# A Flamingo block on Trainium2: the picked results returned as eight bf16 products over three exact parts, with the picked weights loaded second to fifth

## The chip, the cores and the metric

The kernel runs on one core of one Trainium2 chip. The time is that of one execution on the device, in microseconds (us), and the median over several executions is compared. TensorE is called PE in the profile, VectorE DVE, ScalarE ACT, GpSimd POOL and SyncE SP.

## The reference, cut to what matters

The input x is 8 blocks of 128 rows by 128 features. A gated cross attention is added to it, and to that a gated mixture of experts: one shared SwiGLU of width 512 and 16 routed ones of width 128, of which each row takes two.

```python
x = x + tanh(g_xattn) * attention(ctx, ctx, layernorm(x))
n = layernorm(x)
scores = sigmoid(n @ router_w)
top = top_k(scores + expert_bias, 2)
gates = one_hot(top).sum(-2) * scores
y = swiglu(n, shared) + sum_over_e(swiglu(n, routed[e]) * gates[..., e])
x = x + tanh(g_ffn) * y
```

## The kernel before, in words

Everything is float32 unless said otherwise, and all is written by hand: each engine has one list of instructions, in a fixed order, with waits on semaphores. The 8 blocks of 128 rows go in four pairs (G = 4), so most operations are 256 columns wide.

The rest of this section is about what stands behind the attention. The shared expert is cut into 16 chunks (0 to 15): `up` (L936, L937) makes two products of 256 columns into a bank of PSUM, ACT takes the silu of one (L485), DVE multiplies it by the other into `hid` (L716, `share(k)`), and `share_down` (L950) makes two products of 128 columns, which add up in banks 4 and 3 (SUM_BANK).

The routed experts are sorted by how many rows chose them. The two most wanted are "dense": all rows go through them, chunks 16 to 19 for the first (FIRST) and 20 to 23 for the second (SECOND), with `dense_up` and `dense_down` (L965). The rows that chose one of the others get one of 32 slots each, and the next four experts are "picked": the rows in the slots are gathered by products with one-hot tiles (`gather_picked`, L983), ACT copies them (L538), they are turned (L989), DVE spreads their gates (L689 to L692) and joins them (L697), and `pick_up` (L1003, L1008) makes the products with the four picked experts, each expert in one strip of 32 partitions. Then come ACT's silu of them (L542), `hide_picked` on DVE (L701), a turn on PE (`turn_pick_hid`, L1014), DVE's copy (L706), `pick_down` (L1019) and ACT's copy to `pick_y` (L546). `pick_y` has 128 rows, 32 slots for each of four experts. `return_picked` (L1028) makes one product for each block, the one-hot `slot_hotT` by `pick_y`, and adds it to what the shared expert left in banks 4 and 3. `slot_hotT` is the one-hot of the slots, repeated four times (once for each strip), made by POOL as bf16 (L430), turned on PE (`turn_slots`, L995) and copied to float32 by ACT (L534, `copy_slots`).

DVE ends the work: `add_first` (L727) adds the first dense expert to `acc`, `add_summed` (L736, 512 columns, twice) adds banks 4 and 3 with the gate, and `add_second` (L752) adds the second dense expert into `final`. SP and ACT store it. A program's branch behind that, for more picked rows than there are slots, isn't taken.

SP's list: the loads of x, the context and the shared weights, a wait for the list of experts, then six loads of 192 KB of the listed experts (L307, in the order 0 to 5; 0 and 1 are the dense ones), then the stores. `pick_up` waits for loads 2 to 5, `dense_up(n, g)` for load n.

The order of the work around the change is that of the calls at the end of each engine's list: L1127 to L1155 for PE, L537 to L548 for ACT, L814 to L837 for DVE, L413 to L431 for POOL. PE's is, from line 1131:

```python
turn_slots(0); dense_up(0, 0); pick_up(); turn_slots(1); share_down(15)
dense_up(0, 1); turn_pick_hid(); dense_down(0, 0); pick_down()
dense_up(0, 2); dense_down(0, 1); return_picked()
dense_up(0, 3); dense_up(1, 0); dense_down(0, 2); dense_up(1, 1)
```

Among POOL's constants (L393 to L404, early in the kernel) is `slot_ident`, the sum of the four strips of the identity, 128 by 32; behind them stands `inverse_deviation2(1)` (L362), a step of the second layernorm.

Of the kernel before, what the change touches and what calls it, by code (L numbers as in the profile page):

```python
# [13 lines left out]
P = 128  # L14


def flamingo_block(
# [23 lines left out]
    SLOTS = 32  # L41
    LISTED = DENSE + STRIPS
# [15 lines left out]
    with ExitStack() as stack:  # L58
# [86 lines left out]
        slot_hot_bf = sb("slot_hot_bf", [P, B, STRIPS, SLOTS], BF16)  # L145
# [15 lines left out]
        slot_hotT = sb("slot_hotT", [P, B, P])  # L161
# [95 lines left out]
        pick_y_ready = sem("pick_y_ready")  # L257
        slot_hot_turned = sem("slot_hot_turned")
# [39 lines left out]
        def _(sp):  # L298
# [14 lines left out]
            for i in range(LISTED):  # L313
                load_expert(i, listed[i])
# [21 lines left out]
        def _(pool):  # L336
# [60 lines left out]
            for i in range(2, STRIPS):  # L397
                pool.wait_ge(pick_consts_ready, 2 + i)
                pool.tensor_tensor(slot_ident[:, :], slot_ident[:, :], ident[:, i * SLOTS:(i + 1) * SLOTS], ALU.add)\
                    .then_inc(pick_consts_ready, 1)  # L400
            pool.memset(over_weight[:, 0:DENSE], -1.0).then_inc(pick_consts_ready, 1)
# [27 lines left out]
            for t in range(2):  # L429
                pool.tensor_copy(slot_hot_bf[:, 4 * t:4 * t + 4, :, :],  # L430
                                 slot_hot[:, 4 * t:4 * t + 4, None, :].to_broadcast([P, 4, STRIPS, SLOTS])).then_inc(slot_hot_bf_ready, 1)  # L431

        @block.scalar
        def _(act):
# [97 lines left out]
            def copy_slots(t):  # L532
                act.wait_ge(slot_hot_turned, t + 1)
                nc.scalar.copy(slot_hotT[:, 4 * t:4 * t + 4, :].rearrange("p b s -> p (b s)"), bank[TURN_BANK[t]][:, :])\  # L534
# [5 lines left out]
            silu(FIRST)  # L540
            act.wait_ge(pick_up_done, 1)
            nc.scalar.activation(pick_silu[:, :], pick_bank[:, 0:P], ACT.Silu).then_inc(pick_silu_ready, 1)  # L542
            copy_slots(1)
            silu(FIRST + 1)
            act.wait_ge(pick_y_done, 1)
            nc.scalar.copy(pick_y[:, :], pick_bank[:, 0:D]).then_inc(pick_y_ready, 1)  # L546
            for k in range(FIRST + 2, CHUNKS):
                silu(k)  # L548
# [12 lines left out]
        def _(dve):  # L561
# [145 lines left out]

            def gate_dense():
# [10 lines left out]
            def add_first(g):  # L719
                k = FIRST + g  # L720
                dve.wait_ge(down_done, k + 1)
                if g >= 2:
                    dve.wait_ge(sum_added, 2)
                for i in range(2):
                    b = 2 * g + i
                    base = x2 if g < 2 else acc
                    nc.vector.scalar_tensor_tensor(acc[:, b, :], bank[Y_BANK[k - FIRST]][:, i * D:(i + 1) * D], dense_gate[:, b:b + 1], base[:, b, :],  # L727
                                                   ALU.mult, ALU.add).then_inc(acc_ready, 1)

            def add_summed(t):  # L730

                dve.wait_ge(pick_returned, 1)
                if t == 0:
                    dve.wait_ge(acc_ready, 4)
                base = (acc, x2)[t]
                nc.vector.scalar_tensor_tensor(acc[:, 4 * t:4 * t + 4, :].rearrange("p b d -> p (b d)"), bank[SUM_BANK[t]][:, :], tanh_g[:, 1:2],  # L736
                                               base[:, 4 * t:4 * t + 4, :].rearrange("p b d -> p (b d)"), ALU.mult, ALU.add).then_inc(sum_added, 1)

            def add_second(g):
                k = SECOND + g  # L740
                if g < 2:
                    dve.wait_ge(sum_added, 1)
                else:
                    dve.wait_ge(acc_ready, 2 * (g + 1))
# [73 lines left out]
            share(FIRST)  # L818
            hide_picked()
            copy_pick_hid()  # L820
            share(FIRST + 1)
            count_pairs()
            add_first(0)
            share(FIRST + 2)
            add_first(1)
            add_summed(0)
            add_summed(1)
            share(FIRST + 3)
            share(SECOND)
            add_first(2)  # L830
            share(SECOND + 1)
            add_first(3)
# [29 lines left out]
        def _(pe):  # L862
# [128 lines left out]
            def turn_slots(t):  # L991

                pe.wait_ge(slot_hot_bf_ready, t + 1)
                for i in range(4):
                    last = nc.tensor.matmul(bank[TURN_BANK[t]][:, i * P:(i + 1) * P],  # L995
# [26 lines left out]

            def return_picked():

                pe.wait_ge(pick_y_ready, 1)
                pe.wait_ge(slot_hotT_ready, 2)
                for b in range(B):
                    last = nc.tensor.matmul(bank[SUM_BANK[b // 4]][:, (b % 4) * P:(b % 4 + 1) * P], slot_hotT[:, b, :], pick_y[:, :],  # L1028
# [104 lines left out]
            pick_up()  # L1133
# [3 lines left out]
            turn_pick_hid()  # L1137
            pe.wait_ge(slot_hotT_ready, 2)
            dense_down(0, 0)
            pick_down()  # L1140
            dense_up(0, 2)
            dense_down(0, 1)
            return_picked()
            dense_up(0, 3)
            dense_up(1, 0)
            dense_down(0, 2)
            dense_up(1, 1)
            dense_down(0, 3)
# [65 lines left out]
```

## Time and profile before

| what | us |
|---|---|
| median of 3 runs | 62.55 |
| lowest and highest of them | 61.9 and 62.68 |
| the profiled execution | 61.95 |
| its span, first to last instruction | 60.2 |
| PE busy in it | 54.4 (90%) |
| DVE busy | 38.9 (65%) |
| ACT busy | 24.3 (40%) |
| POOL busy | 21.8 (36%) |

All times of rows are counted from the start of the span. The profiled execution's own time is 1.75 us above its span. A duration in a row runs from an instruction's start to its end; the next one of the same engine may start before that end, so what an instruction costs its engine is the distance between starts.

### The profile page before, as it was taken

What the parts mean: (1) busy time and instruction counts of PE and PEld (TensorE: products, weight loads), DVE (VectorE), ACT (ScalarE), POOL (GpSimd) and SP (SyncE); (2) the same over time, 40 slices, a digit from 0 to 9 for tenths busy, and PEclk for the clock granted to TensorE, in tenths of its full rate; (3) what the DMA queues carried; (4) which work ended last, traced back from release to release, by engine and by line L of the source; (5) the groups of instructions that cost most, each with busy time, mean ns of one, the idle gap of its engine ahead of it and who ended that gap; (6) DMA issues with size and microseconds to landing.
All of it is one profiled execution on the core that took longest, in us unless ns stands there. A gap on an engine that the chain in (4) does not pass through costs nothing.

```text
span 60.2 us, 1231 instructions
## 1 busy us (share of the span) xinstructions
PE 54.4 (90%) x370; PEld 45.6 (76%) x370; DVE 38.9 (65%) x165; ACT 24.3 (40%) x72; POOL 21.8 (36%) x51
## 2 busy tenths in 40 slices
PE   4995999999999999999999999999399999999900
PEld 1363598797989899986799998879187998999600
DVE  0038989999893979222289898736225758777850
ACT  0532738868898242255522222244252402223100
POOL 4404069989929969940020534340000000000000
PEclk9999999999999999999999999999999999999999
DMA  0699991000000000000000001687100000000354
GB/s 0 153 281 263 320 371 61 0 0 0 0 16 0 0 0 0 0 0 5 0 0 0 0 0 40 229 261 208 62 0 0 0 11 0 0 0 0 92 143 120
DMA packets 4695, 3.97 MB, mean 66 GB/s; under 512 B 336, under 2 KB 4560, under 8 KB 4688
## 3 DMA queue, kind: packets, MB, share of 16 engines
q1 hardware_dynamic: 4112, 3.47, 18.3%
q10 hardware_dynamic: 576, 0.41, 2.7%
q8 instruction: 3, 0.05, 0.4%
q14 instruction: 4, 0.03, 0.2%
HBM read 3.36 MB, written 0.52 MB: 65 GB/s over the span
## 4 chain that ended last, share of the span: by engine, by line
PE 53%; DVE 14%; DMA 14%; SPq 10%; issue 4%; ACT 1%; DVEq 0%
PE bank L936 14%; PE bank L937 14%; DMA x_sb<-in_x_dram 8%; PE bank L950 8%; DMA tile_w<-in_routed_w_dram 6%; SPq L307 5%; PE bank L965 4%; PE bank L1028 3%; DVE xn L589 3%; DVE stats L573 2%; PE bank L908 2%; DVE final L752 2%; SPq L301 2%; SPq L310 2%; SPq L300 2%
## 5 line engine op out<-in xcount | busy, mean ns | idle before, releaser
L485 ACT ACTIVATE silu_t<-bank 128x256 f32<-128x256 f32 x24 | 9.2, 385 | 20.2 <-PE bank L937 18.8
L716 DVE TENSOR_TENSOR hid<-silu_t,bank 128x256 f32<-128x256 f32 x24 | 10.0, 419 | 8.7 <-ACT silu_t L485 5.5
L950 PEld LDWEIGHTS bank<-shared_sb,hid 128*128 128x128 f32 x64 | 9.2, 191 | 1.3 <-issue 0.4
L950 PE MATMUL bank<-shared_sb,hid 128*128 128x128 f32 x64 | 10.1, 281 | 0.0
L936 PE MATMUL bank<-x2nT,shared_sb 128*128 128x256 f32 x32 | 9.6, 383 | 0.0
L937 PE MATMUL bank<-x2nT,shared_sb 128*128 128x256 f32 x32 | 9.5, 379 | 0.0
L937 PEld LDWEIGHTS bank<-x2nT,shared_sb 128*128 128x128 f32 x32 | 6.1, 190 | 0.8
L965 PEld LDWEIGHTS bank<-tile_w,hid 128*128 128x128 f32 x32 | 4.5, 191 | 0.6 <-DVE hid L716 0.2
L936 PE MATMUL bank<-x2nT,tile_w 128*128 128x256 f32 x16 | 4.9, 390 | 0.0
L936 PEld LDWEIGHTS bank<-x2nT,shared_sb 128*128 128x128 f32 x32 | 4.8, 191 | 0.1
L367 POOL TENSOR_SCALAR x2g<-x,mean_var,rstd 128x128 f32<-128x128 f32 x6 | 4.7, 799 | 0.3
L965 PE MATMUL bank<-tile_w,hid 128*128 128x128 f32 x32 | 4.8, 278 | 0.0
L937 PE MATMUL bank<-x2nT,tile_w 128*128 128x256 f32 x16 | 4.8, 379 | 0.0
L352 POOL TENSOR_TENSOR rstd<-var_eps,neg_half 128x2 f32<-128x2 f32 x4 | 2.8, 702 | 5.3 <-DVE var_eps L580 5.2
L573 DVE BATCH_NORM_STATS2 stats<-x_sb 128x6 f32<-128x128 f32 x8 | 1.9, 284 | 4.3 <-DMA x_sb<-in_x_dram 4.3
L867 PE MATMUL bank<-const-bfloat16-1.0 128*128 128x512 bf16 x8 | 3.5, 612 | 0.8 <-PEq L1186 0.8
L460 ACT ACTIVATE probs<-bank,neg_max 128x128 f32<-128x128 f32 x8 | 2.9, 367 | 1.6 <-DVE neg_max L606 1.6
L362 POOL TENSOR_TENSOR rstd<-var_eps,neg_half 128x2 f32<-128x2 f32 x4 | 2.9, 716 | 1.6 <-DVE var_eps L580 1.6
L937 PEld LDWEIGHTS bank<-x2nT,tile_w 128*128 128x128 f32 x16 | 3.0, 190 | 0.4
L883 PE MATMUL bank<-ctxT,kq 128*128 128x256 f32 x8 | 2.5, 393 | 0.6 <-DVE kq L762 0.6
L373 POOL TENSOR_TENSOR xb<-x_sb,bias_rows 128x256 f32<-128x256 f32 x4 | 2.9, 732 | 0.0
L867 PEld LDWEIGHTS bank<-const-bfloat16-1.0 128*128 128x128 bf16 x8 | 1.0, 136 | 2.5 <-issue 2.5
(146 smaller groups left out, 98.5 us busy)
## 6 DMA issues: line engine op xcount, KB each, us to landing
tile_w<-in_routed_w_dram SPq DMA_DIRECT2D x6, 192.0 KB, 3.3
shared_sb<-in_shared_w_dram SPq DMA_DIRECT2D x1, 768.0 KB, 6.5
out_dram<-final SPq DMA_DIRECT2D x3, 128.0 KB, 1.9
x_sb<-in_x_dram SPq DMA_DIRECT2D x2, 128.0 KB, 4.0
ctx_sb<-in_ctx_dram SPq DMA_DIRECT2D x2, 128.0 KB, 4.0
x_sb<-in_x_dram SPq DMA_DIRECT2D x1, 256.0 KB, 4.9
ctx_sb<-in_ctx_dram SPq DMA_DIRECT2D x1, 256.0 KB, 5.2
params<-in_attn_params_dram ACTq DMA_DIRECT2D x1, 201.0 KB, 2.8
```

The costliest lines, as they stand in the source:

```text
L307: sp.dma_start(tile_w[:, i, :], routed_w[bass.ds(e, 1), :, :].rearrange("e p f -> (e p) f")).then_inc(w_loaded[i], 16)
L362: pool.tensor_tensor(rstd[:, 1, twos(g)], var_eps[:, 1, twos(g)], neg_half[:, :], ALU.pow).then_inc(rstd2_ready, 1)
L367: pool.tensor_scalar(x2g[:, b, 0:D], x2[:, b, :], mean_var[:, 1, b, 0:1], rstd[:, 1, b:b + 1], ALU.subtract, ALU.mult).then_inc(x2n_ready[ ...
L373: pool.tensor_tensor(xb[:, twos(g), :], x_sb[:, twos(g), :], bias_rows[:, None, :].to_broadcast([P, 2, D]), ALU.add)\
L485: nc.scalar.activation(silu_t[:, k % 3, :], bank[UP_BANK[k % 3]][:, 0:256], ACT.Silu).then_inc(silu_ready, 1)
L573: nc.vector.bn_stats(stats[:, n, b, :], src[:, b, :]).then_inc(stats_step, 1)
L716: nc.vector.tensor_tensor(hid[:, k % 3, :], silu_t[:, k % 3, :], bank[UP_BANK[k % 3]][:, 256:512], ALU.mult)\
L867: nc.tensor.matmul(bank[spare][:, :], ones[:, 0:P], ones, start=True, stop=True)
L936: nc.tensor.matmul(dst[:, 0:256], w1, x2nT[:, twos(g), :], start=True, stop=True)
L937: nc.tensor.matmul(dst[:, 256:512], w2, x2nT[:, twos(g), :], start=True, stop=True).then_inc(up_done, 1)
L950: last = nc.tensor.matmul(dst[:, c * P:(c + 1) * P], hid[:, k % 3, i * P:(i + 1) * P], w3s[:, j, :], start=(j == 0 and c == 0), stop=(j == ...
L965: last = nc.tensor.matmul(dst[:, i * D:(i + 1) * D], hid[:, k % 3, i * P:(i + 1) * P], tile_w[:, n, 2 * P:3 * P], start=True, stop=True)
```

## The change

The four experts' strips of `pick_y` are first added into 32 rows by one float32 product with `slot_sum` (the sum of the identity's strips, in three copies), so that each row of the sum comes out three times, in 96 rows. These are split into three bf16 parts that add up to the float32 value: ACT copies all 96 rows to bf16 (the first part), DVE subtracts it (`y_rest`), POOL writes the middle 32 rows of the rest as bf16 (the second part), and DVE takes the last 32 rows of it, rounds them and subtracts (the third). The way back is then eight bf16 products of the one-hot, now 96 rows in bf16, with these parts. `return_picked` moves from behind `dense_down(0, 1)` to behind `dense_up(1, 1)`, `pick_up` behind `dense_up(0, 1)`, `pick_down` behind `dense_down(0, 1)`. The loads of experts 2 to 5 go ahead of that of expert 1. The calls of DVE and ACT follow, and `add_summed` comes behind all of `add_first`. The diff, without the declarations:

```diff
--- before.py
+++ after.py
@@ -39,6 +39,8 @@
     DENSE = TOP
     STRIPS = 4
     SLOTS = 32
+    PARTS = 3
+    ROWS = PARTS * SLOTS
     LISTED = DENSE + STRIPS
     SHARED = G * HJ
     FIRST = SHARED
@@ -142,7 +144,7 @@
         running = sb("running", [P, B], BF16)
         slot = sb("slot", [P, B])
         slot_hot = sb("slot_hot", [P, B, SLOTS])
-        slot_hot_bf = sb("slot_hot_bf", [P, B, STRIPS, SLOTS], BF16)
+        slot_hot_bf = sb("slot_hot_bf", [P, B, PARTS, SLOTS], BF16)
         key_total = sb("key_total", [P, 8], I32)
         over_part = sb("over_part", [P, 8])
         over_sum = sb("over_sum", [P, 1])
@@ -158,7 +160,11 @@
         pick_hid = sb("pick_hid", [P, P])
         pick_hidT = sb("pick_hidT", [P, P])
         pick_y = sb("pick_y", [P, D])
-        slot_hotT = sb("slot_hotT", [P, B, P])
+        slot_sum = sb("slot_sum", [P, PARTS, SLOTS])
+        y_rest = sb("y_rest", [ROWS, D])
+        y_second = sb("y_second", [ROWS, D], BF16)
+        y_parts = sb("y_parts", [ROWS, D], BF16)
+        slot_hotT = sb("slot_hotT", [ROWS, B, P], BF16)
         unlisted = sb("unlisted", [P, E])
         late = sb("late", [P, B])
         left = sb("left", [P, B, E])
@@ -310,7 +323,7 @@
             _, listed = nc.values_load_multi_w_load_instructions(
                 listed_expert[0:1, :], engines=[mybir.EngineType.SP], min_val=0, max_val=E - 1,
                 skip_runtime_bounds_check_because="four bits")
-            for i in range(LISTED):
+            for i in (0, *range(DENSE, LISTED), *range(1, DENSE)):
                 load_expert(i, listed[i])
 
             for g in range(G - 1):
@@ -398,6 +411,8 @@
                 pool.wait_ge(pick_consts_ready, 2 + i)
                 pool.tensor_tensor(slot_ident[:, :], slot_ident[:, :], ident[:, i * SLOTS:(i + 1) * SLOTS], ALU.add)\
                     .then_inc(pick_consts_ready, 1)
+            pool.wait_ge(pick_consts_ready, 2 + STRIPS)
+            pool.tensor_copy(slot_sum[:, :, :], slot_ident[:, None, :].to_broadcast([P, PARTS, SLOTS])).then_inc(slot_sum_ready, 1)
             pool.memset(over_weight[:, 0:DENSE], -1.0).then_inc(pick_consts_ready, 1)
             pool.memset(over_weight[:, DENSE:8], 0.0).then_inc(pick_consts_ready, 1)
             pool.wait_ge(pick_consts_ready, 4 + STRIPS)
@@ -428,7 +443,9 @@
             pool.wait_ge(slot_hot_ready, 1)
             for t in range(2):
                 pool.tensor_copy(slot_hot_bf[:, 4 * t:4 * t + 4, :, :],
-                                 slot_hot[:, 4 * t:4 * t + 4, None, :].to_broadcast([P, 4, STRIPS, SLOTS])).then_inc(slot_hot_bf_ready, 1)
+                                 slot_hot[:, 4 * t:4 * t + 4, None, :].to_broadcast([P, 4, PARTS, SLOTS])).then_inc(slot_hot_bf_ready, 1)
+            pool.wait_ge(y_rest_ready, 1)
+            pool.tensor_copy(y_parts[SLOTS:2 * SLOTS, :], y_rest[SLOTS:2 * SLOTS, :]).then_inc(y_middle_ready, 1)
 
         @block.scalar
         def _(act):
@@ -531,20 +548,24 @@
                 silu(k)
             def copy_slots(t):
                 act.wait_ge(slot_hot_turned, t + 1)
-                nc.scalar.copy(slot_hotT[:, 4 * t:4 * t + 4, :].rearrange("p b s -> p (b s)"), bank[TURN_BANK[t]][:, :])\
+                nc.scalar.copy(slot_hotT[:, 4 * t:4 * t + 4, :].rearrange("p b s -> p (b s)"), bank[TURN_BANK[t]][0:ROWS, :])\
                     .then_inc(slot_hotT_ready, 1)
 
             act.wait_ge(picked_done, 1)
             nc.scalar.copy(picked[:, :], pick_bank[:, 0:D + E]).then_inc(picked_ready, 1)
             copy_slots(0)
             silu(FIRST)
+            copy_slots(1)
+            silu(FIRST + 1)
             act.wait_ge(pick_up_done, 1)
             nc.scalar.activation(pick_silu[:, :], pick_bank[:, 0:P], ACT.Silu).then_inc(pick_silu_ready, 1)
-            copy_slots(1)
-            silu(FIRST + 1)
+            silu(FIRST + 2)
             act.wait_ge(pick_y_done, 1)
             nc.scalar.copy(pick_y[:, :], pick_bank[:, 0:D]).then_inc(pick_y_ready, 1)
-            for k in range(FIRST + 2, CHUNKS):
+            silu(FIRST + 3)
+            act.wait_ge(y_summed, 1)
+            nc.scalar.copy(y_parts[:, :], pick_bank[0:ROWS, 0:D]).then_inc(y_first_ready, 1)
+            for k in range(SECOND, CHUNKS):
                 silu(k)
 
             act.wait_ge(final_ready[G - 1], 1)
@@ -705,6 +726,16 @@
                 dve.wait_ge(pick_hid_turned, 1)
                 nc.vector.tensor_copy(pick_hidT[:, :], pick_bank[:, 0:P]).then_inc(pick_hidT_ready, 1)
 
+            def part_picked():
+
+                dve.wait_ge(y_first_ready, 1)
+                nc.vector.tensor_tensor(y_rest[:, :], pick_bank[0:ROWS, 0:D], y_parts[:, :], ALU.subtract).then_inc(y_rest_ready, 1)
+                dve.wait_ge(y_rest_ready, 1)
+                nc.vector.tensor_copy(y_second[2 * SLOTS:ROWS, :], y_rest[2 * SLOTS:ROWS, :]).then_inc(y_second_ready, 1)
+                dve.wait_ge(y_second_ready, 1)
+                nc.vector.tensor_tensor(y_parts[2 * SLOTS:ROWS, :], y_rest[2 * SLOTS:ROWS, :], y_second[2 * SLOTS:ROWS, :], ALU.subtract)\
+                    .then_inc(y_last_ready, 1)
+
             def gate_dense():
                 dve.wait_ge(dense_part_ready, DENSE)
                 step(nc.vector.reduce_sum(dense_gate[:, :], dense_part[:, :, :, :].rearrange("p i b e -> p (i b) e"), AX))
@@ -719,29 +750,21 @@
             def add_first(g):
                 k = FIRST + g
                 dve.wait_ge(down_done, k + 1)
-                if g >= 2:
-                    dve.wait_ge(sum_added, 2)
                 for i in range(2):
                     b = 2 * g + i
-                    base = x2 if g < 2 else acc
-                    nc.vector.scalar_tensor_tensor(acc[:, b, :], bank[Y_BANK[k - FIRST]][:, i * D:(i + 1) * D], dense_gate[:, b:b + 1], base[:, b, :],
+                    nc.vector.scalar_tensor_tensor(acc[:, b, :], bank[Y_BANK[k - FIRST]][:, i * D:(i + 1) * D], dense_gate[:, b:b + 1], x2[:, b, :],
                                                    ALU.mult, ALU.add).then_inc(acc_ready, 1)
 
             def add_summed(t):
 
                 dve.wait_ge(pick_returned, 1)
-                if t == 0:
-                    dve.wait_ge(acc_ready, 4)
-                base = (acc, x2)[t]
+                dve.wait_ge(acc_ready, 4 * (t + 1))
                 nc.vector.scalar_tensor_tensor(acc[:, 4 * t:4 * t + 4, :].rearrange("p b d -> p (b d)"), bank[SUM_BANK[t]][:, :], tanh_g[:, 1:2],
-                                               base[:, 4 * t:4 * t + 4, :].rearrange("p b d -> p (b d)"), ALU.mult, ALU.add).then_inc(sum_added, 1)
+                                               acc[:, 4 * t:4 * t + 4, :].rearrange("p b d -> p (b d)"), ALU.mult, ALU.add).then_inc(sum_added, 1)
 
             def add_second(g):
                 k = SECOND + g
-                if g < 2:
-                    dve.wait_ge(sum_added, 1)
-                else:
-                    dve.wait_ge(acc_ready, 2 * (g + 1))
+                dve.wait_ge(sum_added, g // 2 + 1)
                 for i in range(2):
                     b = 2 * g + i
                     if b == B - 2:
@@ -816,20 +839,21 @@
             spread_picked()
             join_picked()
             share(FIRST)
+            count_pairs()
+            share(FIRST + 1)
             hide_picked()
+            add_first(0)
             copy_pick_hid()
-            share(FIRST + 1)
-            count_pairs()
-            add_first(0)
             share(FIRST + 2)
             add_first(1)
+            share(FIRST + 3)
+            part_picked()
+            add_first(2)
+            share(SECOND)
+            add_first(3)
+            share(SECOND + 1)
             add_summed(0)
             add_summed(1)
-            share(FIRST + 3)
-            share(SECOND)
-            add_first(2)
-            share(SECOND + 1)
-            add_first(3)
             share(SECOND + 2)
             add_second(0)
             share(SECOND + 3)
@@ -992,7 +1016,7 @@
 
                 pe.wait_ge(slot_hot_bf_ready, t + 1)
                 for i in range(4):
-                    last = nc.tensor.matmul(bank[TURN_BANK[t]][:, i * P:(i + 1) * P],
+                    last = nc.tensor.matmul(bank[TURN_BANK[t]][0:ROWS, i * P:(i + 1) * P],
                                             slot_hot_bf[:, 4 * t + i, :, :].rearrange("p r s -> p (r s)"), ident_bf[:, :], start=True, stop=True)
                 last.then_inc(slot_hot_turned, 1)
 
@@ -1020,12 +1044,20 @@
                                             tile_w[:, DENSE + r, 2 * P:3 * P], start=True, stop=True, tile_position=(0, SLOTS * r))
                 last.then_inc(pick_y_done, 1)
 
+            def sum_picked():
+
+                pe.wait_ge(slot_sum_ready, 1)
+                pe.wait_ge(pick_y_ready, 1)
+                nc.tensor.matmul(pick_bank[0:ROWS, 0:D], slot_sum[:, :, :].rearrange("p c s -> p (c s)"), pick_y[:, :],
+                                 start=True, stop=True).then_inc(y_summed, 1)
+
             def return_picked():
 
-                pe.wait_ge(pick_y_ready, 1)
+                pe.wait_ge(y_middle_ready, 1)
+                pe.wait_ge(y_last_ready, 1)
                 pe.wait_ge(slot_hotT_ready, 2)
                 for b in range(B):
-                    last = nc.tensor.matmul(bank[SUM_BANK[b // 4]][:, (b % 4) * P:(b % 4 + 1) * P], slot_hotT[:, b, :], pick_y[:, :],
+                    last = nc.tensor.matmul(bank[SUM_BANK[b // 4]][:, (b % 4) * P:(b % 4 + 1) * P], slot_hotT[:, b, :], y_parts[:, :],
                                             start=False, stop=True, skip_group_check=True)
                 last.then_inc(pick_returned, 1)
 
@@ -1130,27 +1162,27 @@
             turn_picked()
             turn_slots(0)
             dense_up(0, 0)
-            pick_up()
             turn_slots(1)
             share_down(15)
             dense_up(0, 1)
-            turn_pick_hid()
+            pick_up()
             pe.wait_ge(slot_hotT_ready, 2)
             dense_down(0, 0)
+            dense_up(0, 2)
+            turn_pick_hid()
+            dense_down(0, 1)
             pick_down()
-            dense_up(0, 2)
-            dense_down(0, 1)
+            dense_up(0, 3)
+            sum_picked()
+            dense_down(0, 2)
+            dense_up(1, 0)
+            dense_down(0, 3)
+            dense_up(1, 1)
             return_picked()
-            dense_up(0, 3)
-            dense_up(1, 0)
-            dense_down(0, 2)
-            dense_up(1, 1)
-            dense_down(0, 3)
             dense_up(1, 2)
             dense_down(1, 0)
             dense_up(1, 3)
             dense_down(1, 1)
-            pe.wait_ge(pick_y_ready, 1)
             dense_down(1, 2)
             dense_down(1, 3)
```

## Rows read from the trace of the kernel before

**Rows 1.** Busy time by stretches: us, then each engine's busy time, PEclk, DMA.

```profile
42.00:44.00 2.00, 1.02 (x14) 0.53 (x13) 0.42 (x1) 0.38 (x1) 0.00 (x0) 1.00 0.17 62
```

**Rows 2.** The chain that ended last, 34 to 60.3 us: start us, us, what.

```profile
39.30 0.33 SPq L307
...
39.82 3.38 DMA tile_w<-in_routed_w_dram
...
55.57 0.40 ACT silu_t L485
...
55.99 0.05 DVE hid L716
...
57.71 0.26 DVE final L752
```

**Rows 3.** Timeline of PE from 35 us: start us, us, line, operation.

```profile
42.08 0.28 PE L1003 MATMUL bank<-ones_mat,pick_spread 128*128 128x1 f32 x2
43.33 0.64 PE L1008 MATMUL bank<-tile_w,pickedT 128*32 128x256 f32 x8 [0.98 <-DMA tile_w<-in_routed_w_dram]
43.90 0.40 PE L995 MATMUL bank<-ident_bf,slot_hot_bf 128*128 128x128 bf16 x4
44.14 0.66 PE L950 MATMUL bank<-shared_sb,hid 128*128 128x128 f32 x4
44.64 0.60 PE L936 MATMUL bank<-x2nT,tile_w 128*128 128x256 f32 x2
...
45.50 0.27 PE L1014 MATMUL bank<-ident,pick_hid 128*128 128x128 f32 x1
...
46.16 0.42 PE L1019 MATMUL bank<-tile_w,pick_hidT 128*32 128x128 f32 x8
46.51 0.70 PE L936 MATMUL bank<-x2nT,tile_w 128*128 128x256 f32 x2
...
47.48 0.61 PE L965 MATMUL bank<-tile_w,hid 128*128 128x128 f32 x4
47.93 1.95 PE L1028 MATMUL bank<-pick_y,slot_hotT 128*128 128x128 f32 x16
49.71 0.60 PE L936 MATMUL bank<-x2nT,tile_w 128*128 128x256 f32 x2
...
54.51 0.60 PE L936 MATMUL bank<-x2nT,tile_w 128*128 128x256 f32 x2
```

**Rows 4.** Line 307, the loads of the listed experts: issue to landing.

```profile
DMA to landing us min/median/max: 2.4/3.3/3.4
```

**Rows 5.** Line 995, bf16 products of the slots' turning: duration ns min/median/max, starts.

```profile
L995 PEld LDWEIGHTS bank<-ident_bf,slot_hot_bf x8: 95/98/98, 40.8 to 44.0; 128*128 128x128 bf16 x8
L995 PE MATMUL bank<-ident_bf,slot_hot_bf x8: 219/219/229, 40.9 to 44.1; 128*128 128x128 bf16 x8
```

**Rows 6.** Timeline of ACT, 36 to 60.3 us.

```profile
44.03 0.28 ACT L542 ACTIVATE pick_silu<-bank 128x128 f32<-128x128 f32 x1 [1.37 <-PE bank L1008]
...
46.65 0.27 ACT L546 COPY pick_y<-bank 128x128 f32<-128x128 f32 x1 [0.56 <-PE bank L1019]
```

**Rows 7.** Timeline of DVE, 33 to 60.3 us.

```profile
40.99 0.22 DVE L691 TENSOR_REDUCE pick_gate<-pick_part 128x4 f32<-128x64 f32 x1
...
45.81 0.29 DVE L706 COPY pick_hidT<-bank 128x128 f32<-128x128 f32 x1 [1.12 <-PE bank L1014]
46.12 0.42 DVE L716 TENSOR_TENSOR hid<-silu_t,bank 128x256 f32<-128x256 f32 x1
...
49.91 0.75 DVE L736 SCALAR_TENSOR_TENSOR acc<-bank,tanh_g,acc 128x512 f32<-128x512 f32 x1 [0.87 <-PE bank L1028]
...
56.33 1.64 DVE L752 SCALAR_TENSOR_TENSOR final<-bank,dense_gate,acc 128x128 f32<-128x128 f32 x6
```

**Rows 8.** Timeline of POOL, 12 to 60.3 us.

```profile
15.62 0.28 POOL L393 CAST ident_bf<-ident 128x128 bf16<-128x128 f32 x1
...
18.09 0.73 POOL L362 TENSOR_TENSOR rstd<-var_eps,neg_half 128x2 f32<-128x2 f32 x1 [0.96 <-DVE var_eps L580]
```

More of the change, by code:

```diff
@@ L257, in flamingo_block @@
         pick_y_ready = sem("pick_y_ready")
+        slot_sum_ready = sem("slot_sum_ready")
+        y_summed = sem("y_summed")
+        y_first_ready = sem("y_first_ready")
+        y_rest_ready = sem("y_rest_ready")
+        y_middle_ready = sem("y_middle_ready")
+        y_second_ready = sem("y_second_ready")
+        y_last_ready = sem("y_last_ready")
         slot_hot_turned = sem("slot_hot_turned")
```

## The prediction

> **What bounds the kernel now.** I read the stretches first, then the chain, then PE's list, and last what PE waits for.
>
> From 34 to 56 us PE is busy in every stretch of 2 us but one: between 42 and 44 it has 1.02 us of work, at a granted clock of 1.00 [rows 1]. The timeline names the hole: 0.98 us, ended by the DMA of the experts' weights, ahead of the first product of `pick_up` [rows 3]. The chain that ended last runs through this: six issues on SP, the fifth at 39.30, the sixth at 39.82 with 3.38 us to its landing, then PE without a break to 55.55, ACT's silu of the last chunk (55.57), DVE's product (55.99) and the last additions, the last of them at 57.71 for 0.26 us [rows 2]. So from 43.2 us on PE's list is the bound, and behind it a fixed tail: chunk 23's ups start at 54.51, ACT takes them 1.06 us later, DVE 0.42 later, and six additions in 1.64 us end at 57.97 [rows 2, 3, 7]. What shortens PE's list ahead of 54.51 shortens the time, as long as DVE keeps up.
>
> **What is taken off PE's list.** Two things.
>
> *The way back.* `return_picked` is 16 instructions, 47.93 to 49.71: 1.78 us, or 0.111 each (a float32 product is two instructions) [rows 3]. The bf16 products of the slots' turning have the same shape, 128 rows of columns by 128. Four of them take 0.24 us of the list (43.90 to 44.14); from the other side, four span 0.40 and one alone 0.219, so they follow each other by 0.06 [rows 3, 5]. Eight: 0.46 us. Saved: 1.32.
>
> *The wait.* The product ahead of it starts at 42.08, two instructions of 0.11, so PE is ready for the weights at 42.30 and starts at 43.33: 1.03 us lost [rows 3]. After the change the four picked tiles are issues two to five. The fifth goes out at 39.30, and landing takes 2.4 to 3.4 us [rows 2, 4], so they are there by 42.7 at the latest; issue six, now the second dense expert, lands at 43.2 and is wanted at 48.5. And `pick_up` itself comes later, behind `turn_slots(1)` (0.24), `share_down(15)` (44.14 to 44.64, 0.50) and `dense_up(0, 1)` (44.64 to 45.50, 0.86) [rows 3]: 42.08 + 1.60 = 43.68. Even the sixth landing would do. The whole wait goes, and the margin to the fifth landing is 1.0 us. Saved: 1.03.
>
> **What is added to PE's list.** `sum_picked` is one float32 product, two instructions of 0.111: 0.22 us. Changes between narrow and full products cost a little (a pair of ups takes 0.97 behind `pick_down`, 46.51 to 47.48, against 0.86 elsewhere [rows 3]); I count 0.05 for their new order. Net: 1.32 + 1.03 - 0.22 - 0.05 = 2.08 us.
>
> **Does a new wait come in?** I walked PE's new list with these distances: `pick_up` 43.68, `dense_down(0,0)` 44.45, `dense_up(0,2)` 44.95, turn 45.81, `dense_down(0,1)` 45.92, `pick_down` 46.47, `dense_up(0,3)` 46.82, `sum_picked` 47.79, `dense_down(0,2)` 48.01, `dense_up(1,0)` 48.46, `dense_down(0,3)` 49.32, `dense_up(1,1)` 49.77, `return_picked` 50.63, `dense_up(1,2)` 51.09, `dense_down(1,0)` 51.96, `dense_up(1,3)` 52.41. The last started at 54.51 before: 2.10 earlier.
>
> - Turn of the picked hidden rows: ACT's silu came 0.70 behind L1008's start and took 0.28 (43.33 to 44.03) [rows 3, 6], so 44.6 to 44.9 now; DVE's product, at most the 0.42 of one of 256 columns [rows 7], makes it ready at 45.3. PE comes at 45.81: margin 0.5.
> - `pick_down`: the turn at 45.50 let `pick_down` start at 46.16, DVE's copy of 0.29 between [rows 3, 7]: 0.66. Now 45.81 + 0.66 = 46.47, just when PE comes. Margin 0, the tightest place. I take no wait.
> - `sum_picked`: `pick_y` began 0.49 behind `pick_down` and took 0.27 [rows 3, 6]: ready at 47.25, PE comes at 47.79.
> - The three parts: the sum is in PSUM 0.4 behind 47.79, at 48.2, but ACT has chunk 19's silu first (48.0 to 48.4). Its copy ends at 48.7. No row has these DVE steps. The nearest are the copy of 128 columns from PSUM (0.29) for the subtraction, with one second operand more, and the reduction of 64 columns behind its own wait (0.22) for the two steps on 32 partitions [rows 7]. I take 0.30 + 0.25 + 0.25 = 0.80; the lower bound is three at 0.22, 0.66; the upper one three at the 0.42 of a product of 256 columns, 1.3. POOL's cast runs beside DVE's last two; the nearest is the 0.28 of the identity's cast of 128 by 128 [rows 8], with both queues' waits 0.4. Ready at 49.5. PE wants them at 50.63: margin 1.1, since `return_picked` has been moved behind three more ups and downs. Nothing else is left in POOL's list, so nobody waits behind that cast.
> - DVE: this is the part that can bite. `add_first(2)` ends at 50.1, chunk 20 at 50.4, `add_first(3)` at 51.0, and chunk 21 waits for ACT until 51.24. So the parts may cost 0.26 more before anyone feels it. Then chunk 21 (0.34), `add_summed` twice (0.67 from start to start, 49.91 at 0.75 long [rows 7]), chunk 22, two additions (0.27 each, six take 1.64 [rows 7]) make DVE ready for chunk 23 at 53.8. Its silu is ready at 52.41 + 1.06 + 0.42 = 53.89. Margin 0.1. Then the tail of 1.98 us ends at 55.87, 2.10 ahead of 57.97.
>
> `count_pairs` (four small steps, 0.9 at the 0.22 of L691 each [rows 7]) now stands ahead of chunk 17. DVE is through with chunk 16 at 43.1 and would wait for chunk 17's silu till 44.3 (ups at 42.82, 1.06 and 0.42): hidden, with 0.3 to spare; uncovered it would cost at most its 0.9. POOL's new copy into `slot_sum` (at most some 0.3, by the same cast) lies ahead of `inverse_deviation2(1)`, before which POOL sat idle for 0.96 us till 18.09 [rows 8]: hidden; without this cover 0.3. The narrower `slot_hot_bf` and the bf16 `slot_hotT` make POOL's and ACT's copies no longer; both had been done well ahead of PE's wants. I count 0 for each.
>
> Against the 61.95 of the profiled execution the sum is 61.95 - 2.08 = 59.87. The runs' median is 62.55, though, and executions lie from 61.9 to 62.68; the middle between the profiled execution and the median is 62.25, and I subtract there: **60.2 us**. By the median alone it would be 60.5.
>
> **A rule that speaks against the change.** The turning's rows show bf16 products of 128 columns 0.06 us apart, each with weights of its own that load in 0.098 beside the one before [rows 5]. The Trainium skill, page TensorE: Matmul & The Clock Gate, section Back-to-back issue gap, gives some 81 ns a product for a stream of weight load and matmul pairs at 128 columns, and 56 only for one without loads. By that rule the eight would take 0.65 rather than 0.46. The same page (Weight-path perf modes) has the fast weight load only for 128 non-float32 columns; the turning's weights are now 96 columns wide, and at its P / 1.2 ns each loads in an estimated 80 ns. With both the time would be about 0.4 higher, 60.6. The row is of this kernel and decides for the way back; for the 96 columns it is only near, so the rule stays a rival, below.
>
> **The rivals.**
>
> *A. DVE becomes the bound (15%).* Three steps are new in its list and `add_summed` comes between chunks 21 and 22. For it: the margin of 0.1 ahead of chunk 23. Against it: 0.26 of slack ahead of that, and each step is small. At the upper bound of 1.3 the steps are 0.5 over, less 0.26 and 0.1; with dearer waits between the steps, 0.15 to 0.7: about 60.6.
>
> *B. PE waits in the picked chain (13%).* `pick_down` has no margin, and DVE's `add_first(0)` (0.6) now stands ahead of the copy that it needs. If that runs late, or the silu of the picked rows queues behind chunk 17's, PE stands for 0.3 to 0.6: about 60.7.
>
> *C. The bf16 products follow each other more slowly (10%).* Eight on the way back and eight narrower turnings; the dear end is float32's 0.111 against 0.06: 16 x 0.05 = 0.8. So 60.6 to 61.0. That the way back does not speed up at all, as if it still issued 16 instructions, would cost 1.3: 61.5.
>
> *D. The wait for weights does not go (8%).* If the picked tiles land together whatever their order, or the loads are slower by more than 1.0 us, then the hole only moves. Gain 1.05: 61.2. Against it: the landings of 2.4 to 3.4 us [rows 4].
>
> *E. Slower (4%): the granted clock.* It was 1.00 even in the stretch with a hole of 0.98 us [rows 1], which is 2.4 GHz. Should it fall to 1.2 GHz behind 42 us, each us of PE's list takes two. The list from 42.3 to 52.4 is 10 us long, so the gain of 2.08 is eaten once it has been low for over 2.1 us' worth of work, and the kernel is measurably slower from 3.3 on: 63.8 or more. Nothing in the rows speaks for it; PE idles less than before.
>
> **How the numbers follow.** The forecast has 50%, its own spread 59.7 to 60.7 from the two bases. A measurement of this kernel can tell about 2% from no change, 1.25 us. A, B and C end mostly under 61.0, D and the dear end of C within 2%. Faster by over 2%: 0.49 + 0.14 + 0.12 + 0.09 + 0.02 = 0.86. Same: 0.10. Slower: 0.04. The range goes from 59.5 (the cheap bounds of the DVE steps don't help PE, so only the base's spread and a few tenths) to 61.3, which takes in A, B, C's rows and D's middle.
>
> **What would show it.** In the profile after: no idle time on PE ended by a DMA behind 40 us, and L1008's start near 43.7; eight bf16 instructions on the way back spanning about 0.65 with the last one's length; their start near 50.6, the parts ready a us earlier; chunk 23's ups near 52.4 and the span near 58.1. Wrong would be: an idle stretch of DVE filled up and ACT's silu of chunk 23 waiting on nobody while DVE is late (A), a wait ahead of `pick_down` or the turn (B), bf16 products 0.08 or more apart (C), a wait for weights (D), or a granted clock under 1.00 (E). The prediction is wrong altogether if PE's list is shorter by 2 us and the end does not follow.

## The result and the profile after

The changed kernel takes 59.93 us in the median (59.65 to 60.45, 4 runs), against 62.61 (61.9 to 62.87, 4 runs) before: a ratio of 0.9618, with a 95% interval of 0.9495 to 0.974. The ratios here and below compare only executions within 1.5% of the fastest of their kernel, so they are not the quotients of the medians. The forecast was 60.2, within 59.5 to 61.3. The profiled execution took 59.71 us, its span is 57.9.

PE's timeline of the changed kernel, the rows that answer to those of before [rows 3]:

```profile
40.68 0.39 PE L1019 MATMUL bank<-ident_bf,slot_hot_bf 128*96 128x128 bf16 x4
40.90 0.65 PE L960 MATMUL bank<-x2nT,tile_w 128*128 128x256 f32 x2
...
43.41 0.28 PE L1027 MATMUL bank<-ones_mat,pick_spread 128*128 128x1 f32 x2
43.62 0.64 PE L1032 MATMUL bank<-tile_w,pickedT 128*32 128x256 f32 x8
44.19 0.71 PE L989 MATMUL bank<-tile_w,hid 128*128 128x128 f32 x4
...
45.60 0.27 PE L1038 MATMUL bank<-ident,pick_hid 128*128 128x128 f32 x1
45.71 0.61 PE L989 MATMUL bank<-tile_w,hid 128*128 128x128 f32 x4
46.26 0.42 PE L1043 MATMUL bank<-tile_w,pick_hidT 128*32 128x128 f32 x8
...
47.58 0.38 PE L1051 MATMUL bank<-pick_y,slot_sum 128*96 128x128 f32 x2
47.80 0.61 PE L989 MATMUL bank<-tile_w,hid 128*128 128x128 f32 x4
...
50.42 0.61 PE L1060 MATMUL bank<-y_parts,slot_hotT 96*128 96x128 bf16 x8
50.87 0.65 PE L960 MATMUL bank<-x2nT,tile_w 128*128 128x256 f32 x2
...
52.23 0.60 PE L960 MATMUL bank<-x2nT,tile_w 128*128 128x256 f32 x2
```

No row of PE in this stretch shows idle time ahead of it. The picked products start 0.21 behind the small product ahead of them (43.41 to 43.62), where it was 1.25 (42.08 to 43.33). The way back takes 0.45 (50.42 to 50.87) where it took 1.78, and the sum 0.22. The second dense expert's last ups start at 52.23, 2.28 ahead of the 54.51 of before.

Not all of that is the change. The first turning of slots starts at 40.68 here, and its row before is:

```profile
40.94 0.39 PE L995 MATMUL bank<-ident_bf,slot_hot_bf 128*128 128x128 bf16 x4
```

That lies ahead of everything that was moved on PE. The 0.26 us between the two need no change of the kernel: b_load_order_only below, which is the kernel before in all but the order of the loads, has its first turning at 40.63. So from here on I measure from the first turning. To the last ups it was 13.57 and is 11.55, 2.02 less. To the end of the last addition it was 17.03 (57.97) and is 15.01.

DVE's timeline of the changed kernel, from chunk 19 on:

```profile
48.20 0.42 DVE L747 TENSOR_TENSOR hid<-silu_t,bank 128x256 f32<-128x256 f32 x1 [1.04 <-ACT silu_t L502]
48.53 0.28 DVE L732 TENSOR_TENSOR y_rest<-bank,y_parts 96x128 f32<-96x128 f32 x1
48.85 0.22 DVE L734 CAST y_second<-y_rest 32x128 bf16<-32x128 f32 x1
49.10 0.28 DVE L736 TENSOR_TENSOR y_parts<-y_rest,y_second 32x128 bf16<-32x128 f32 x1
49.42 0.61 DVE L755 SCALAR_TENSOR_TENSOR acc<-bank,dense_gate,x 128x128 f32<-128x128 f32 x2
49.95 0.41 DVE L747 TENSOR_TENSOR hid<-silu_t,bank 128x256 f32<-128x256 f32 x1
50.27 0.60 DVE L755 SCALAR_TENSOR_TENSOR acc<-bank,dense_gate,x 128x128 f32<-128x128 f32 x2
51.04 0.42 DVE L747 TENSOR_TENSOR hid<-silu_t,bank 128x256 f32<-128x256 f32 x1 [0.16 <-ACT silu_t L502]
51.38 1.40 DVE L762 SCALAR_TENSOR_TENSOR acc<-bank,tanh_g,acc 128x512 f32<-128x512 f32 x2
52.70 0.41 DVE L747 TENSOR_TENSOR hid<-silu_t,bank 128x256 f32<-128x256 f32 x1
53.02 0.60 DVE L775 SCALAR_TENSOR_TENSOR final<-bank,dense_gate,acc 128x128 f32<-128x128 f32 x2
53.72 0.42 DVE L747 TENSOR_TENSOR hid<-silu_t,bank 128x256 f32<-128x256 f32 x1
54.05 1.64 DVE L775 SCALAR_TENSOR_TENSOR final<-bank,dense_gate,acc 128x128 f32<-128x128 f32 x6
```

These rows show how little room is left. The three steps of the parts take 0.89 of the list (48.53 to 49.42). Two additions take 0.52 of it where the product behind them needn't wait (51.37 to 51.89 in e_parts_dearer), so DVE could have taken chunk 21 at 50.79 and took it at 51.04, and chunk 23 at 53.54 and took it at 53.72: 0.25 and 0.18 us are all the slack behind chunk 19. The tail of six additions is the 1.64 of before [rows 7].

POOL and the loads, one row each, from POOL's timeline and from the answer on the loads' line:

```profile
48.88 0.34 POOL L448 CAST y_parts<-y_rest 32x128 bf16<-32x128 f32 x1 [9.49 <-DVE y_rest L732]
```

```profile
DMA to landing us min/median/max: 2.7/4.2/4.7
```

The cast is done at 49.22 and the third part at 49.38; the way back starts at 50.42.

### The profile page after: what moved, and what is told of

Same layout as the page of the kernel before. It is cut to its first block, busy times and chain, and to the rows that moved or that the text cites. A ratio compares the mean times of both kernels' runs of the same rounds, so it can differ in the third digit from the quotient of the medians.

```text
span 57.9 us, 1224 instructions
## 1 busy us (share of the span) xinstructions
PE 53.5 (92%) x364; PEld 44.9 (78%) x364; DVE 39.3 (68%) x168; ACT 24.2 (42%) x73; POOL 22.1 (38%) x53
## 4 chain that ended last, share of the span: by engine, by line
PE 68%; DVE 18%; DMA 6%; issue 2%; ACT 1%; DVEq 0%
PE bank L960 19%; PE bank L961 18%; PE bank L974 13%; DMA x_sb<-in_x_dram 6%; PE bank L989 4%; DVE stats L594 4%; DVE xn L610 4%; PE bank L932 2%; DVE final L775 2%; DVE mean_var L598 2%; DVE var_eps L601 2%; PE bank L938 2%; PE bank L912 1%; PE bank L925 1%; PE bank L1007 1%
```

## The experiments

Ends are given as the distance from the first turning of slots to the end of the last addition in each kernel's profile: 17.03 before, 15.01 changed.

In the code cuts, `...` marks lines left out.

**The loads.** Only the order of the loads, once taken out of the changed kernel and once put into the one before.

```diff
 # a_old_load_order: changed kernel
-            for i in (0, *range(DENSE, LISTED), *range(1, DENSE)):
+            for i in range(LISTED):
 # b_load_order_only: kernel before
-            for i in range(LISTED):
+            for i in (0, *range(DENSE, LISTED), *range(1, DENSE)):
```

> The changed kernel with the loads back in the order 0 to 5. Theory (the new order of PE's list alone removes the wait): the sixth landing, near 43.3 us in the changed kernel's profile, is ahead of pick_up's start at 43.6, so no wait for weights and the time of the changed kernel, 59.9 to 60.0 us, within 0.2. Rival (the order of the loads is needed): a wait of 0.3 to 0.6 us on a DMA at the picked products and 60.3 us or more.

> The kernel before with only the loads of experts 2 to 5 put ahead of expert 1. Theory: the picked products wait for the fifth landing in place of the sixth, some 0.5 us earlier, so the wait of 0.98 falls to about 0.5 and the profile's span to about 59.7 from 60.2. Rival (the six tiles land together, whatever their order): the wait stays near 1.0 and the time at 62.6.

The first: 60.01 us median, 15.02 (40.59 to 55.61). PE's timeline of a_old_load_order has no wait:

```profile
43.33 0.28 PE L1027 MATMUL bank<-ones_mat,pick_spread 128*128 128x1 f32 x2
43.53 0.64 PE L1032 MATMUL bank<-tile_w,pickedT 128*32 128x256 f32 x8
```

Its sixth load went out at 38.7 and landed 4.4 later, at 43.1, 0.4 ahead of the picked products. This isn't the luck of one execution: in each of the nine profiles here with `pick_up` in its late place, the last of the six landings comes 0.3 to 1.1 us ahead of the picked products. The order of the loads is not needed once `pick_up` stands later. The second: 62.16 against 62.02 of the kernel before beside it, ratio 1.0019 (0.9961 to 1.0078), no difference that the clock can tell. Its trace still shows one, smaller than expected. PE's timeline of b_load_order_only:

```profile
41.77 0.28 PE L1003 MATMUL bank<-ones_mat,pick_spread 128*128 128x1 f32 x2
42.73 0.64 PE L1008 MATMUL bank<-tile_w,pickedT 128*32 128x256 f32 x8 [0.68 <-DMA tile_w<-in_routed_w_dram]
```

The wait is 0.68 where it was 0.98, and the distance to the end 16.74, 0.29 less. The tiles do land one after another (the fifth at 42.6, the sixth at 43.1), so the rival falls, but the gain is 0.3, not 0.5. In this kernel the second issue held SP for 1.43 us (before, the third did, for 1.24): counted from the first turning the fifth load went out 0.2 later than before, and that is about the missing part.

**The way back in float32, in the late place.** The sum, the parts and the bf16 products are out (ACT's copy and POOL's cast of the parts too), the one-hot is again repeated four times, and the order of PE's list otherwise stays.

```diff
 # c_float32_way_back: changed kernel
-        slot_hotT = sb("slot_hotT", [ROWS, B, P], BF16)
+        slot_hotT = sb("slot_hotT", [P, B, P])
...
-            part_picked()
...
-                pe.wait_ge(y_middle_ready, 1)
-                pe.wait_ge(y_last_ready, 1)
+                pe.wait_ge(pick_y_ready, 1)
                 for b in range(B):
-                    last = nc.tensor.matmul(bank[SUM_BANK[b // 4]][:, (b % 4) * P:(b % 4 + 1) * P], slot_hotT[:, b, :], y_parts[:, :],
+                    last = nc.tensor.matmul(bank[SUM_BANK[b // 4]][:, (b % 4) * P:(b % 4 + 1) * P], slot_hotT[:, b, :], pick_y[:, :],
...
-            sum_picked()
```

> The changed kernel with the way back in float32, in its new late place: no sum product, no parts, sixteen instructions by pick_y. Theory: PE's list grows by 1.78 - 0.45 - 0.22 = 1.1 us, and the end with it: span 59.0, time about 61.0. Rival (DVE is as much the bound, and the way back is half hidden behind it): the end moves by 0.5 or less.

60.84 us (60.61 to 60.89), ratio to before 0.9854 (0.9787 to 0.9922); the end is at 16.08 (40.61 to 56.69), 1.07 later than in the changed kernel. PE's timeline of c_float32_way_back:

```profile
50.13 1.95 PE L1054 MATMUL bank<-pick_y,slot_hotT 128*128 128x128 f32 x16
51.92 0.60 PE L955 MATMUL bank<-x2nT,tile_w 128*128 128x256 f32 x2
```

1.79 for the sixteen. This kernel is also the other half of the change alone: the new order, and with it the end of the wait, without the bf16. It gains 0.95 of the 2.02 (17.03 to 16.08), the bf16 products with their sum 1.07.

**The parts left out.** The second and third parts are gone, and the way back adds the first part three times over.

```diff
 # d_first_part_only: changed kernel
-            pool.wait_ge(y_rest_ready, 1)
-            pool.tensor_copy(y_parts[SLOTS:2 * SLOTS, :], y_rest[SLOTS:2 * SLOTS, :]).then_inc(y_middle_ready, 1)
...
-            part_picked()
...
-                pe.wait_ge(y_middle_ready, 1)
-                pe.wait_ge(y_last_ready, 1)
+                pe.wait_ge(y_first_ready, 1)
```

> The changed kernel without the second and third parts: DVE's three steps and POOL's cast are gone, and the way back adds the first part three times. PE's list is untouched. Theory (the steps are hidden): the end does not move, within 0.1 us of span. Rival (DVE has become the bound and the parts cost time): 0.3 to 0.8 us less.

59.76 us (59.58 to 59.84) and 15.02 (40.64 to 55.66): nothing moved. Where they stand in the changed kernel, the three DVE steps and the POOL cast cost no time.

**The parts made dearer.** Four more subtractions among them, into a tile that nobody reads.

```diff
 # e_parts_dearer: changed kernel, in part_picked
                 dve.wait_ge(y_second_ready, 1)
+                for i in range(4):
+                    nc.vector.tensor_tensor(y_extra[:, i, :], y_rest[:, :], y_rest[:, :], ALU.subtract)
...
```

> The changed kernel with four more subtractions of 96 by 128 on DVE among the parts, whose results nobody reads, at about 0.21 us each: 0.84 in all. Theory: DVE waits 0.16 ahead of chunk 21 and 0.13 ahead of chunk 23 in the changed kernel, so 0.29 is swallowed and the end comes 0.5 to 0.6 later: span 58.4 to 58.5. Rival (PE alone is the bound, DVE has room): no more than 0.1 later.

60.28 us median, end at 15.48 (40.87 to 56.35), 0.47 later. DVE's timeline of e_parts_dearer:

```profile
49.30 0.89 DVE L738 TENSOR_TENSOR y_extra<-y_rest 96x128 f32<-96x128 f32 x4
50.20 0.28 DVE L739 TENSOR_TENSOR y_parts<-y_rest,y_second 32x128 bf16<-32x128 f32 x1
...
51.37 0.60 DVE L758 SCALAR_TENSOR_TENSOR acc<-bank,dense_gate,x 128x128 f32<-128x128 f32 x2
51.89 0.41 DVE L750 TENSOR_TENSOR hid<-silu_t,bank 128x256 f32<-128x256 f32 x1
...
54.39 0.41 DVE L750 TENSOR_TENSOR hid<-silu_t,bank 128x256 f32<-128x256 f32 x1
54.72 1.63 DVE L778 SCALAR_TENSOR_TENSOR final<-bank,dense_gate,acc 128x128 f32<-128x128 f32 x6
```

The four subtractions hold DVE's list for 0.90 (49.30 to 50.20), so 0.90 went in and 0.47 came out: 0.43 was swallowed, not 0.29. The slack of the two waits counted by starts is 0.25 + 0.18 = 0.43, and that fits. The expectation had added idle times, as in the bracket of chunk 21's row. They count from the end of the instruction before, which lies some 0.08 behind the moment when the next one could have started (50.87 against 50.79 there). PE did not wait for the parts (they were ready at 50.48, it came at 50.62); the delay went through DVE alone, which here has no pause left behind chunk 19. So in the changed kernel DVE is 0.4 us short of being the bound.

**The way back early.** Its call stands behind `dense_down(0, 2)`.

```diff
 # f_early_return: changed kernel, PE's list
             dense_down(0, 2)
+            return_picked()
             dense_up(1, 0)
             dense_down(0, 3)
             dense_up(1, 1)
-            return_picked()
```

> The changed kernel with the way back right behind dense_down(0, 2), at 48.2 us on PE's list. Theory: the parts are ready at 49.4, so PE stands there for about 1.2 us, and the end comes later by about that: span 59.1. Rival (PE's own order makes the wait good, or the parts are ready sooner than the last DVE step shows): a wait under 0.6.

61.42 us (61.32 to 61.48), 1.5 above the changed kernel; the runs of the kernel before beside it lay from 60.92 to 63.46, and the ratio to them is 1.0032 (0.9999 to 1.0064), so the clock shows no gain left. The trace is clearer. PE's timeline of f_early_return, and behind it four rows of DVE's:

```profile
48.10 0.61 PE L989 MATMUL bank<-tile_w,hid 128*128 128x128 f32 x4
49.79 0.61 PE L1060 MATMUL bank<-y_parts,slot_hotT 96*128 96x128 bf16 x8 [1.07 <-POOL y_parts L448]
50.23 0.65 PE L960 MATMUL bank<-x2nT,tile_w 128*128 128x256 f32 x2
```

```profile
49.40 0.28 DVE L736 TENSOR_TENSOR y_parts<-y_rest,y_second 32x128 bf16<-32x128 f32 x1
...
53.08 0.42 DVE L747 TENSOR_TENSOR hid<-silu_t,bank 128x256 f32<-128x256 f32 x1 [0.37 <-ACT silu_t L502]
...
55.58 0.41 DVE L747 TENSOR_TENSOR hid<-silu_t,bank 128x256 f32<-128x256 f32 x1
55.91 1.64 DVE L775 SCALAR_TENSOR_TENSOR final<-bank,dense_gate,acc 128x128 f32<-128x128 f32 x6
```

The four instructions ahead need 0.44, so PE could have gone on at 48.54 and goes on at 49.79: 1.25 lost. The releaser is put down to POOL; DVE's third part, which PE waits for as well, began at 49.40 and was 0.28 long, so it ended at 49.68. The end is at 16.57 (40.98 to 57.55), 1.56 later, where about 1.2 was expected. The rest is DVE's. Its work from chunk 21 to chunk 23, with `add_summed` in it, takes 2.50 (53.08 to 55.58). PE starts the ups of these two chunks 2.68 apart in the changed kernel (49.55 to 52.23), because the way back lies between them, and only 2.18 apart here (51.59 to 53.77). So chunk 23 starts at 55.58 on DVE though its silu has ended at 55.21. PE lost 1.25, DVE another 0.3.

**Two attempts to use what is left.** Chunk 23's ups ahead of `dense_down(1, 0)`, and `dense_down(1, 1)` ahead of chunk 23's ups.

```diff
 # g_last_up_earlier: changed kernel, PE's list, then DVE's
-            dense_down(1, 0)
             dense_up(1, 3)
+            dense_down(1, 0)
             dense_down(1, 1)
...
-            add_second(0)
             share(SECOND + 3)
+            add_second(0)
...
 # h_second_down_earlier: changed kernel, PE's list, then DVE's
             dense_down(1, 0)
+            dense_down(1, 1)
             dense_up(1, 3)
-            dense_down(1, 1)
...
             add_second(0)
+            add_second(1)
             share(SECOND + 3)
...
```

> The changed kernel with the last ups ahead of dense_down(1, 0) on PE, and on DVE chunk 23's product ahead of the first two of the last additions. Theory (DVE is as full as PE in the last 5 us): chunk 23's hidden rows come 0.4 earlier, but eight additions instead of six stand behind them, and the end moves by less than 0.2 us either way. Rival (PE's list alone sets the end): 0.4 us less, 59.5.

> The changed kernel with dense_down(1, 1) ahead of the last ups on PE, and on DVE the additions of the second pair of blocks ahead of chunk 23's product. Theory (DVE's six additions are the tail, and there are 0.16 us of idle time ahead of chunk 23): the last silu comes 0.44 later, chunk 23's product likewise, but only four additions stand behind it; the end comes 0.1 us earlier by the trace, span 57.8, too little for the clock to tell. Rival (the last product of PE is the bound of the tail): 0.2 to 0.4 later.

The first: 60.09 us median, end at 15.18 (40.91 to 56.09), 0.17 later, as expected. The last silu did come 0.44 earlier (12.18 from the turning, not 12.62), but eight additions in one go stand behind chunk 23. DVE's timeline of g_last_up_earlier:

```profile
53.60 0.42 DVE L747 TENSOR_TENSOR hid<-silu_t,bank 128x256 f32<-128x256 f32 x1 [0.26 <-PE bank L989]
53.94 2.15 DVE L775 SCALAR_TENSOR_TENSOR final<-bank,dense_gate,acc 128x128 f32<-128x128 f32 x8
```

One step had been overlooked: chunk 23's product was held up by PE. There are three buffers for the hidden rows, and the product for chunk 23 may not overwrite chunk 20's before `dense_down(1, 0)` has read them; this order puts that behind the last ups. So of the 0.44 only 0.35 reached DVE.

The second: 59.77 us (59.64 to 61.21) beside the changed kernel's 59.88 (59.8 to 61.52), no difference; by the trace its end is 15.17 (40.84 to 56.01), 0.16 later where I expected 0.1 earlier. Its chain of what ended last says why:

```profile
54.33 0.43 DVE hid L747
...
54.80 0.50 PE bank L990 x2
...
55.40 0.35 DVE final L775
```

Now two of the additions wait for PE's last products: my expectation failed, its rival held, though at 0.16 and not 0.2 to 0.4. Of the three orders tried, that of the changed kernel ends first by the traces; 0.16 us is too little for the clock to tell.

**The changed kernel again**, on the chip of the last one.

> The changed kernel once more, unaltered, on the same chip as the run beside it: 59.7 to 60.4 us, and from the first product of the slots' turning to the end of the last addition 15.01 us, as in its first profile.

59.88 us median of 7 against 62.51 of the kernel before beside it, ratio 0.9695 (0.9594 to 0.9797); 15.02 from the turning (42.32) to the end (57.34). The profiled execution's span is 59.5: the 1.6 us more lie all ahead of the turning, and behind it nothing differs from the first profile. Why the first 40 us came out longer there isn't settled by these runs.

## Why the prediction was right

- *PE's list is the bound and the end follows it.* It got shorter by 2.02 us from the first turning on, and the end came 2.02 earlier. The sum had 2.08. c_float32_way_back shows it from the other side: 1.07 back into the list, 1.07 at the end.
- *The way back saves 1.32.* 1.78 to 0.45, so 1.33. Rival C falls: the bf16 products follow each other by 0.056 us, and the turnings of 96 columns take the same 0.22 for four as those of 128.
- *The wait of 1.03 goes.* It went (1.25 to 0.21 from start to start, 1.04). Of the two reasons given, the later place does it alone, as the prediction said it would ("even the sixth landing would do"): a_old_load_order keeps the whole gain. The margin was a little smaller than the 1.0 that was put. Landing took up to 4.7 us from issue here, against the 3.4 taken from before [rows 4]. The fifth issue at 38.6 with its 4.2 landed at 42.8, the sixth at 39.1 with 4.2 at 43.3, and the picked products came at 43.62: 0.8 and 0.3. Rival D didn't happen; a bound taken from six landings of one execution was too narrow.
- *The sum costs 0.22, changes of shape 0.05.* The sum 0.22 (47.58 to 47.80). The changes of shape were put too low: what is left of the 2.02 for them is 1.33 + 1.04 - 0.22 - 2.02 = 0.13. `dense_down(0, 0)` behind the narrow picked products takes 0.54 (44.19 to 44.73) where such a group takes 0.44 elsewhere (47.80 to 48.24), and the ups behind the bf16 products 0.92 where they take 0.87. From the first turning, the last ups came 0.08 later than they were put. One sign was met by luck: L1008's start was put near 43.7, but by the walk that is where the small product ahead of it starts, and the picked products would start at 43.9. They came at 43.62 because this execution was 0.26 ahead.
- *No wait in the picked chain.* `pick_down` started at 46.26, DVE's copy having begun at 45.91 with 0.29: no idle time in the row, with the margin of nearly nothing that was forecast. It started 0.55 behind `dense_down(0, 1)`, the 0.55 of before (45.61 to 46.16). Rival B did not come.
- *The parts are hidden.* They took 0.89 where 0.80 was taken, within 0.66 to 1.3, and d_first_part_only shows that they cost nothing. The slack before chunk 21 was put at 0.26 and is 0.25, that before chunk 23 at 0.1 and is 0.18. Rival A was the closest: by e_parts_dearer, 0.43 more makes DVE the bound, and the upper bound of 1.3 for the parts, 0.41 above the 0.89, would have just fitted in.
- *The moved steps cost nothing.* `count_pairs` took 0.75 in DVE's pause ahead of chunk 17, and 0.50 us of idle time was still left there; POOL's new copy took 0.26 at 16.69, and POOL still sat idle for 0.64 us behind it, ahead of the norm's step (0.96 before); the turning starts no later than before.
- *The absolute time.* 60.2 was reckoned from a base of 62.25, between the one profiled execution and the median. 59.93 is 0.22 above the 59.71 of the profiled one. The base was the weaker half of this number, and that the median came within 0.3 of 60.2 is in part luck: executions of the kernel before lay from 60.92 to 64.21 over all series. The medians fell by 2.68, of which the traces place 2.02 behind the first turning; no trace shows the rest behind the turning, and ahead of it executions differ without any change (40.63 to 40.94 in the kernels with the old list of PE, 40.68 and 42.32 in two of the changed kernel). Its cause stays open.
- *The granted clock* stayed at 1.00 in the changed kernel's stretches from 40 us on (2.4 GHz). Rival E did not come.

Of the rule against the change: the trace shows 0.056 us between the bf16 products of the way back (0.45 for eight), whose weights are all new and load in about 0.097 beside them. So the 81 ns of the Trainium skill (TensorE: Matmul & The Clock Gate, Back-to-back issue gap) does not hold for the eight here, and its isolated figure of 56 ns does. The estimate of 80 ns for the loads of 96 columns was too low as well (123 ns, below), but that cost no time.

## What to carry to other kernels

Where one engine's list has no gaps, as PE's here, the gain of an edit can be added up from start-to-start distances, and it reaches the end as long as every other engine's list still has slack at the places where it is asked for; that slack is found from start to start too, not from the idle times in brackets. Work that is ready, put ahead of the instruction that waits for a load, took away the whole wait of 1.04 us here; reordering the loads alone took 0.3 of it and was not needed beside the other. A chain of small steps over three engines cost nothing because the call that needs its result was moved behind it by more than its length (1.8 us from the sum's start to the ready parts); in the earlier place it cost 1.25 us of PE's list plus 0.3 on DVE.

## What the runs showed of the hardware that was not expected

The weight load of the bf16 products with 96 columns of weights is longer than that of those with 128. From the answer on the turning's line and on the way back's line of the changed kernel (duration in ns, min/median/max; starts):

```profile
L1019 PEld LDWEIGHTS bank<-ident_bf,slot_hot_bf x8: 123/123/123, 40.6 to 41.9; 128*96 128x96 bf16 x8
```

```profile
L1060 PEld LDWEIGHTS bank<-y_parts,slot_hotT x8: 95/97/99, 50.2 to 50.8; 96*128 96x128 bf16 x8
```

123 ns for 96 columns against 97 for 128, and 98 for the turning of before, also 128 columns [rows 5]; the prediction had estimated 80. That fits the Trainium skill's condition for the fast weight load, 128 weights and not float32 (TensorE: Matmul & The Clock Gate, Weight-path perf modes). The products' starts did not move, 0.22 for four in both, so here it costs nothing.

The time from issue to landing is not a property of the load alone. It was 2.4 to 3.4 us before and 2.7 to 4.7 after, with the same sizes. In ten of the eleven profiles of this case at least one issue held SP for 0.77 to 1.43 us where the others took 0.33 to 0.42, and it was the second, third, fifth or sixth. From the first issue to the last landing, though, it took 6.5 to 7.3 us in all eleven. So where the issues run close together, the loads behind take longer each and still land at about the same time. A margin is better reckoned from that whole distance than from one load's landing time. What holds an issue stays open.
